# Expert stage of a gated two-layer network: 24 groups of 512 slots, or 39 groups of 256 placed by tables counted on the chip

### What does this kernel compute?

```python
N = B * T; E = router_w.shape[0]
C = max(math.ceil(CAPACITY_FACTOR * N / E), 1)          # CAPACITY_FACTOR = 1.5
chosen_e = jnp.argmax(probs, axis=-1)
pos = ...                                               # place of the row among those of its expert
kept = pos < C
buf = jnp.zeros((E, C, D)).at[chosen_e, pos_c].add(x_flat * kept[:, None])
h = jax.nn.gelu(jnp.einsum('ecd,edf->ecf', buf, w1) + b1[:, None, :], approximate=False)   # D = 256, F = 1024
eo = jnp.einsum('ecf,efd->ecd', h, w2) + b2[:, None, :]
y = eo[chosen_e, pos_c] * (chosen_p * kept)[:, None]
```

### Which lines change?

The slots are taken in groups of 256. An expert's 1,536 slots are 6 blocks of 256, and only the blocks that hold a row are computed. With 8,192 rows these are at most (8192 - 8) // 256 + 8 = 39. VectorE counts the blocks of each expert at the end of the routing and writes three tables of 39 numbers (expert, block read, block written); SyncE loads them into registers to address its transfers. If fewer blocks are needed, the rest of the 39 groups still run and are written past the slots' part or over unused blocks. All of `eo_d` is set to zero during the first attention, 12 transfers of 1 MB. Weights and biases are loaded, and the weights split, once for each group instead of once for each expert, into two raw buffers, the splits in four parts. The GELU's results have four buffers instead of two. The rounding of the odd hidden blocks is made by ScalarE. Down has three matmuls of 256 columns in place of one of 512 and one of 256, and its output needs one addition instead of two.

```diff
-    G = CAP // 3
+    G = 256
     GT = G // P
-    NG = 3
+    BLOCKS = CAP // G
+    NH = (N - E0) // G + E0
...
+            def expert_at(g):
+                return sp.value_load(expert_of[0:1, g.off:g.off + 1], min_val=0, max_val=E0 - 1) if g.off else 0
...
+            def weights(g):
+                if (g - 2).begun:
+                    sp.wait_ge(z["wh_done"].of(g - 2), z["wh_done"].at(g - 2))
+                    sp.wait_ge(z["wl_done"].of(g - 2), z["wl_done"].at(g - 2))
+                e = bass.ds(expert_at(g), 1)
+                raw = w_raws[g.parity]
+                sp.dma_start(raw[:, 0:C * F0], w1_0[e].rearrange("e p c f -> p (e c f)")).then_inc(z["w_came"].of(g), 16)
+                sp.dma_start(raw[:, C * F0:2 * C * F0], w2_0[e].rearrange("e p c f -> p (e c f)")).then_inc(z["w_came"].of(g), 16)
...
+                    if n == 0 and ZERO_PARTS <= s.off < 2 * ZERO_PARTS:
+                        part = s.off - ZERO_PARTS
+                        sp.dma_start(eo_tiles[:, part * zero_part:(part + 1) * zero_part, :],
+                                     zeros[:].unsqueeze(1).to_broadcast([P, zero_part, D])).then_inc(s_eo_zeroed, 16)
...
                     slots(At(0, 0))
+                    sp.wait_ge(s_eo_zeroed, 16 * ZERO_PARTS)
+                    sp.wait_ge(s_tables, 3)
+                    slots(At(0, 1))
...
+                    for n_g in range(NH):
+                        g = At(0, n_g)
+                        if (g + 2).within(NH):
+                            slots(g + 2)
+                            weights(g + 2)
                         sp.wait_ge(z["eo_done"].of(g), z["eo_done"].at(g))
-                        sp.dma_start(pick(eo_v, g), eo[:, g.parity]).then_inc(z["eo_stored"].of(g), 16)
+                        sp.dma_start(eo_v[bass.ds(out_at(g), 1)].rearrange("g p t d -> p (g t) d"), eo[:, g.parity])\
+                            .then_inc(z["eo_stored"].of(g), 16)
... ScalarE
-                            nc.scalar.activation(hid[:, fc % 2, :], ps[:, 4 + fc % 2, 0:G], ACT.Gelu,
-                                                 bias=b1_in[:, e.parity, fc:fc + 1]).then_inc(z["hid_done"].sem, 1)
+                            nc.scalar.activation(hid[:, fc % 4, :], ps[:, 2 + fc % 4, 0:G], ACT.Gelu,
+                                                 bias=b1_in[:, g.off % 3, fc:fc + 1]).then_inc(z["hid_done"].sem, 1)
+                            if fc % 2 == 1:
...
+                                nc.scalar.activation(hid_hi[:, fc, :], hid[:, fc % 4, :], ACT.Copy).then_inc(z["hid_hi_made"].sem, 1)
+                        if (g + 1).within(NH):
                             turned(g + 1)
-                        if t == 1 and (e + 1).within(E0):
-                            split_weights(e + 1)
+                            split_weights(g + 1)
... TensorE
+                        pe.wait_ge(z["wl_done"].of(g), z["wl_done"].at(g, PARTS // 2))
                         pe.wait_ge(z["xg_lo_done"].of(g), z["xg_lo_done"].at(g))
...
-                                    mm = pe.matmul(ps[:, 4 + fc % 2, 0:G], w_hl[:, q, w, at:at + P], xt[:, g.parity, c, :],
-                                                   start=(k == 0), stop=(k == 5))
+                                    mm = pe.matmul(ps[:, 2 + fc % 4, 0:G], w_hl[:, q, w, at:at + P],
+                                                   xt[:, q, c, :], start=(k == 0), stop=(k == 5))
...
+                        pe.wait_ge(z["wl_done"].of(g), z["wl_done"].at(g))
                         for fc in range(FC):
                             pe.wait_ge(z["hid_lo_done"].of(g), z["hid_lo_done"].at(g, fc + 1))
...
-                                pe.matmul(ps[:, i, :], hid_hi[:, fc, i * P:(i + 1) * P], w_hl[:, q, :, at:at + D],
-                                          start=(fc == 0), stop=False, skip_group_check=True)
-                                mm = pe.matmul(ps[:, i, 0:D], hid_lo[:, fc, i * P:(i + 1) * P], w_hl[:, q, 0, at:at + D],
-                                               start=False, stop=(fc == FC - 1), skip_group_check=True)
+                                for ht, w in ((hid_hi, 0), (hid_hi, 1), (hid_lo, 0)):
+                                    mm = pe.matmul(ps[:, q, i * D:(i + 1) * D], ht[:, fc, i * P:(i + 1) * P], w_hl[:, q, w, at:at + D],
+                                                   start=(fc == 0 and i == 0 and k == 0), stop=(fc == FC - 1 and k == 2), skip_group_check=True)
... VectorE
+                    def split_weights(g):
+                        if (g - 2).begun:
+                            dve.wait_ge(z["down_done"].of(g - 2), z["down_done"].at(g - 2))
+                        for k in range(PARTS):
+                            cols = slice(k * 4096 // PARTS, (k + 1) * 4096 // PARTS)
+                            dve.wait_ge(z["wh_done"].of(g), z["wh_done"].at(g, k + 1))
+                            nc.vector.tensor_tensor(w_hl[:, g.parity, 1, cols], w_raws[g.parity][:, cols], w_hl[:, g.parity, 0, cols],
+                                                    ALU.subtract).then_inc(z["wl_done"].sem, 1)
...
+                            if fc % 2 == 0:
+                                nc.vector.tensor_copy(hid_hi[:, fc, :], hid[:, fc % 4, :]).then_inc(z["hid_hi_done"].sem, 1)
+                                dve.wait_ge(z["hid_hi_done"].of(g), z["hid_hi_done"].at(g, fc // 2 + 1))
+                            else:
+                                dve.wait_ge(z["hid_hi_made"].of(g), z["hid_hi_made"].at(g, fc // 2 + 1))
+                            nc.vector.tensor_tensor(hid_lo[:, fc, :], hid[:, fc % 4, :], hid_hi[:, fc, :], ALU.subtract)\
                                 .then_inc(z["hid_lo_done"].sem, 1)
...
-                            nc.vector.tensor_tensor(eo_sum[:, i % 2, :], ps[:, i, 0:D], b2_in[:, e.parity, :], ALU.add)\
-                                .then_inc(z["eo_half"].sem, 1)
-                            dve.wait_ge(z["eo_half"].of(g), z["eo_half"].at(g, i + 1))
-                            nc.vector.tensor_tensor(eo[:, g.parity, i, :], ps[:, i, D:2 * D], eo_sum[:, i % 2, :], ALU.add)\
+                            nc.vector.tensor_tensor(eo[:, g.parity, i, :], ps[:, g.parity, i * D:(i + 1) * D], b2_in[:, g.off % 3, :], ALU.add)\
                                 .then_inc(z["eo_done"].sem, 1)
```

More of the change, by code:

```diff
@@ L110, in run_steps @@
         step(At(0, s, span))
[L113 to L129, removed]
 def flamingo_gated(nc, x, ctx_in, consts, gates, wq, wk, wv, wp, b_proj, router, w1_0, b1_0, w2_0, b2_0,
@@ L149, in flamingo_gated @@
     FAR = float(1 << 20)
-    assert S == P and C == 2 and DH == 16 and CAP % (3 * P) == 0 and B % 8 == 0
+    assert S == P and C == 2 and DH == 16 and CAP % G == 0 and B % 8 == 0
     LEAD, TAIL, WARM, SPAN = 4, (13, 6), 16, 8
@@ L154, in flamingo_gated @@
     ATTENTION_WORDS = 18432
+    QK_AT, PROB_AT = 7950, 12558
+    PARTS = 4
     ZERO_PARTS = 12
@@ L199, in flamingo_gated @@
         neg_one = cst[:, 287:288]
+        at = 288
+        group_no = cst[0:1, at:at + NH]
+        block_from = cst[0:1, at + NH:at + NH + E0 * BLOCKS].rearrange("p (e k) -> p e k", k=BLOCKS)
+        ones_below = cst[0:1, at + NH + E0 * BLOCKS:at + NH + E0 * BLOCKS + (E0 - 1) * E0].rearrange("p (e k) -> p e k", k=E0)
         ones_r = sb("ones_r", [P, P], F32R)
@@ L282, in flamingo_gated @@
         phase.close()
-        xg = psb("xg", [P, 2, GT, D])
+        xg = psb("xg", [P, 3, GT, D])
         xgt_hi = psb("xgt_hi", [P, 2, C, G], F32R)
         xgt_lo = psb("xgt_lo", [P, 2, C, G], F32R)
-        hid = psb("hid", [P, 2, G])
+        hid = psb("hid", [P, 4, G])
         hid_hi = psb("hid_hi", [P, FC, G], F32R)
+        eo = psb("eo", [P, 2, GT, D])
+        used = 3 * GT * D + 4 * C * G + 4 * G + FC * G + 2 * GT * D
+        psb("gap0", [P, QK_AT - used])
+        w_raw1 = psb("w_raw1", [P, 4096])
+        psb("gap2", [P, PROB_AT - QK_AT - 4096])
+        n_above = psb("n_above", [1, E0, BLOCKS])
+        n_blocks = psb("n_blocks", [1, E0])
+        n_unused = psb("n_unused", [1, E0 - 1])
+        n_below = psb("n_below", [1, E0 - 1, E0])
+        first_group = psb("first_group", [1, E0 - 1])
+        from_group = psb("from_group", [1, NH, E0 - 1])
+        skipped = psb("skipped", [1, NH, E0 - 1])
+        expert_f = psb("expert_f", [1, NH])
+        skips = psb("skips", [1, NH])
+        block_f = psb("block_f", [1, NH])
+        expert_of = psb("expert_of", [1, NH], I32)
+        block_of = psb("block_of", [1, NH], I32)
+        out_of = psb("out_of", [1, NH], I32)
+        tables = E0 * BLOCKS + E0 + E0 - 1 + (E0 - 1) * E0 + E0 - 1 + 2 * NH * (E0 - 1) + 6 * NH
+        psb("gap3", [P, 2048 - tables])
         hid_lo = psb("hid_lo", [P, FC, G], F32R)
[L292 to L295, removed]
+        psb("gap4", [P, ATTENTION_WORDS - PROB_AT - 2048 - FC * G])
         w_hl = psb("w_hl", [P, 2, 2, 4096], F32R)
[L297 to L300, removed]
+        w_raw0 = psb("w_raw0", [P, 4096])
```

(121 more changed lines are left out.)

47 lines of the change are left out of this document (19 added, 28 removed).

### Where does the old version spend its time?

How to read it: one execution, slowest core, us unless ns; L and a number is a source line. 1 busy time by engine, 2 the same in 40 slices (tenths; PEclk the granted TensorE clock), 3 DMA queues, 4 the chain that set the end, 5 groups by cost and what they waited for, 6 DMA issues and landing times.

```text
span 2280.4 us, 54116 instructions
## 1 busy us (share of the span) xinstructions
PE 2163.2 (95%) x18768; PEld 1805.4 (79%) x18768; DVE 1727.3 (76%) x4618; ACT 1228.6 (54%) x2527; POOL 1300.2 (57%) x2248
## 2 busy tenths in 40 slices
PE   7999999996999999999789999999899999999996
PEld 5888888885788888888677888888777777777775
DVE  5888888885565757565579888888578888888886
ACT  4766666664332323233256666666556666666663
POOL 5788878876000000000077777777478888888886
PEclk9999999998999999999989999999999999999999
DMA  6422222221222212221132222222100000000000
GB/s 234 150 67 63 63 65 67 67 64 54 91 95 77 95 38 95 77 95 38 57 129 69 70 72 76 70 70 69 50 17 29 29 29 28 28 28 28 28 24 17
DMA packets 125440, 148.70 MB, mean 65 GB/s; under 512 B 13834, under 2 KB 117522, under 8 KB 122772
## 3 DMA queue, kind: packets, MB, share of 16 engines
q1 hardware_dynamic: 119060, 128.84, 17.4%
q0 software_dynamic: 6144, 16.79, 2.3%
HBM read 86.86 MB, written 58.72 MB: 64 GB/s over the span
## 4 chain that ended last, share of the span: by engine, by line
PE 66%; DVE 12%; POOL 10%; issue 6%; DMA 3%; ACT 2%; POOLq 0%; SPq 0%; ACTq 0%; DVEq 0%
PE ps L1224 12%; PE ps L1093 9%; PE ps L1238 8%; PE ps L1078 5%; PE ps L1240 4%; PE ps L1032 4%; DVE u2g L1298 3%; PE ps L1169 3%; PE ps L1181 3%; PE ps L992 3%; PE ps L1125 2%; DVE h_st L1267 2%; PE ps L945 2%; POOL h_rs L622 2%; POOL k_rs L583 2%
## 5 line engine op out<-in xcount | busy, mean ns | idle before, releaser
L671 POOL COPY slot_in<-slot_all 128x1 int32<-128x1 int32 x64 | 12.4, 193 | 567.3 <-DMA eo_d<-eo 567.3
L916 ACT ACTIVATE hid<-ps,b_in 128x512 f32<-128x512 f32 x192 | 132.4, 690 | 361.5 <-PE ps L1224 338.7
L1367 DVE TENSOR_REDUCE nmax<-ps 128x16 f32<-128x2048 f32 x128 | 292.5, 2285 | 35.6 <-PE ps L1049 35.3
L849 ACT ACTIVATE prob_t<-ps 128x2048 f32<-128x2048 f32 x128 | 241.0, 1882 | 78.3 <-PE ps L1032 78.3
L1238 PE MATMUL ps<-w_hl,hid_hi 128*128 128x512 f32 x768 | 269.6, 394 | 0.0
L1224 PE MATMUL ps<-xgt_hi,w_hl 128*128 128x512 f32 x768 | 243.3, 393 | 1.5 <-DVE xgt_lo L1568 1.5
L992 PE MATMUL ps<-w2f,a_t 128*128 128x256 f32 x1024 | 241.8, 379 | 0.0
L992 PEld LDWEIGHTS ps<-w2f,a_t 128*128 128x128 f32 x1024 | 194.5, 190 | 27.0
L1240 PE MATMUL ps<-w_hl,hid_lo 128*128 128x256 f32 x768 | 214.9, 280 | 0.0
L761 ACT ACTIVATE z<-ps,h_rs 128x256 f32<-128x256 f32 x256 | 123.7, 563 | 165.4 <-POOL h_rs L626 165.4
L645 POOL TENSOR_TENSOR km_r<-qk,cst 128x512 fp32r<-128x512 f32 x128 | 133.8, 1045 | 131.1 <-ACT qk L839 131.0
(11 more groups left out here) (207 smaller groups left out, 6226.1 us busy)
## 6 DMA issues: line engine op xcount, KB each, us to landing
c_t<-in_ctx_in_dram SPq DMA_DIRECT2D x128, 128.0 KB
w_raw<-in_w_dram SPq DMA_DIRECT2D x16, 1024.0 KB, 7.9
x_d<-x SPq DMA_DIRECT2D x128, 128.0 KB, 2.4
slots_d<-zeros SPq DMA_DIRECT2D x12, 1024.0 KB, 6.2
xg<-slots_d SPq DMA_DIRECT2D x24, 512.0 KB, 4.6
eo_d<-eo SPq DMA_DIRECT2D x24, 512.0 KB, 3.2
x_in<-in_x_dram SPq DMA_DIRECT2D x64, 128.0 KB, 2.1
x_in<-x_d SPq DMA_DIRECT2D x64, 128.0 KB, 3.2
```

The lines of the kernel that those rows point to most:

```text
L849: nc.scalar.activation(prob_t[:].rearrange("p a k -> p (a k)"), scores.rearrange("p a k -> p (a k)"), ACT.Exp, scale=SOFT).then_inc(y["exp ...
L916: nc.scalar.activation(hid[:, fc % 2, :], ps[:, 4 + fc % 2, 0:G], ACT.Gelu, bias=b1_in[:, e.parity, fc:fc + 1]).then_inc(z["hid_done"].sem, 1)
L1367: nc.vector.tensor_reduce(nmax[:, b.parity, :, 0:4], scores.rearrange("p a (r k) -> p a r k", k=P), AX_X, ALU.max, negate=True).then_inc(y ...
```

### What were the times without the change?

| | before |
|---|---|
| time, median of 3 | 2283.8 us (2282.38 to 2287.07) |
| profiled execution: time, span | 2282.22 us, 2280.4 us |
| PE busy | 2163.2 us (95%) |
| DVE busy | 1727.3 us (76%) |
| ACT busy | 1228.6 us (54%) |
| expert stage: first row load issued to last output's addition | 571.2 to about 1131.9 us |
| TensorE's wait for the first rows of the stage | 13.0 us |
| granted clock inside the stage | 1.00 |
| DMA busy share inside the stage, 60 us windows | 0.15 to 0.27 |
| DMA while the share was 0.92 (570 to 580 us) | 340 GB/s |
| half of an expert's weights (1 MB), issue to landing | 7.9 us |

### What was predicted before the run?

TensorE was taken to bound the expert stage; 2283.8 us, less 88 for fewer slots, plus 3 for the second group's weights, less 1, gave about 2198 us, with 2184 to 2245 us for 8 in 10.

### Faster or slower?

New time over old: 0.9573, so faster.

| | before | after |
|---|---|---|
| time, median | 2283.34 us (2282.38 to 2287.07, 4 runs) | 2186.17 us (2184.33 to 2190.05, 4 runs) |
| span of the profiled execution | 2280.4 us | 2182.5 us |
| PE / DVE / ACT busy | 2163.2 / 1727.3 / 1228.6 us | 2066.9 / 1782.2 / 1413.6 us |
| bytes moved, mean rate | 148.70 MB, 65 GB/s | 226.11 MB, 104 GB/s |

The ratio of after to before is 0.9573, with a 95% interval of 0.9558 to 0.9588: 97 us less, where 86 were forecast.

The account below looks back on a forecast made before the run.

Parts of the forecast that it names:

- A group costs TensorE 11.8 us: Expert stage: 96 matmuls at 0.118 us plus four transposes; 462 us for 39 groups against 550, a gain of 88 us.
- VectorE comes near, with 10.6 us of 11.8: Expert stage: VectorE's split, remainders, roundings and additions fill 10.6 us per group; TensorE stays the limit.
- The weights for each group are hidden: Expert stage: DMA moves 2.5 MB a group, some 215 GB/s against 340 seen; two raw buffers leave time for 7.9 us landings.
- The second group's weights cost 3 us once: Stage start: they can be asked for only when the first group begins, then must be split; about 3 us, once.
- Start and end give 1 us: Stage's ends: the last output saves 1.5 us of additions; the sum counts 1 us.
- cost nothing, as forecast: Before the stage: the tables' dozen tiny operations fall mostly into the 13 us TensorE waits for the first rows.
- The strongest way to a loss: Expert stage: ScalarE, VectorE and weight loads set the pace; above 14.1 us a group it loses; chance of slower 0.06.

Follow-up runs that it names:

- change, constants 440 wide: Changed kernel, 39 groups, its table of constants widened from 431 to 440 by nine unused columns, which moves buffers allocated behind it: 2189.59 us.
- 48 groups, constants 440: Changed kernel with all 48 groups of 256 in place of 39, its table of constants 440 wide: 2284.32 us, ratio to before 1.0005.
- 48 groups, constants 447: Run with 48 groups again, its table of constants 447 wide in place of 440: 2283.31 us.
- 48 groups, weights moved back: Kernel with 48 groups, constants 440 wide, its split weights beginning 64 bytes later: 2298.19 us, ratio to before 1.0069.

### Why was the prediction right, and where its sum was off?

The main cause is the count of slots. The changed kernel computes 39 x 256 = 9,984 slots instead of 12,288, on an engine, TensorE, that is full throughout the stage. With all 48 groups of 256 computed, which are as many slots as before, and the weights placed against the rows as in the change, the kernel took 2298.2 us. The nine groups left out are thus worth 112 us; the new form at this place costs 15 us against the 2283.5 us of the kernel before, and 97 us remain. With the weights 64 bytes away the nine groups are worth 106 us (2284.3 against 2178.3), and the new form costs 1 us.

- *A group costs TensorE 11.8 us, from the 0.118 us at which matmuls of 256 columns with fresh weights start in the attention.* It measured 11.82 us, so the stage from its first matmul of up to its last output took 462.8 us against 552.0, 89 us less where 88 were forecast. The way of pricing was right: TensorE does not wait in this stage, nor among the matmuls that the price was read from. That it came out to the last digit is partly luck. The 96 matmuls took 11.47 us instead of 11.3 and the turn 0.36 instead of 0.5, and with the weights 64 bytes earlier a group takes 11.55 us.
- *VectorE comes near, with 10.6 us of 11.8, but does not set the pace; a few tenths are lost in some groups.* It is busy for 10.2 us, and after the first group no matmul of the stage waits. With all roundings of the hidden layer given to it, its busy share rose from 86% to 96%, and the kernel took 2187.8 us, the same. The part of the change that puts every other rounding on ScalarE therefore brought nothing measurable here.
- *The weights for each group are hidden; the DMA has room.* It moved 236 GB/s, where 215 were forecast, and a half of the weights landed in 6.7 us. With weights loaded and split for two groups only, which takes away 37 of the loads and splits, the kernel took 2188.2 us: they cost nothing that can be measured.
- *The second group's weights cost 3 us once.* This is the term that was wrong: they cost nothing. They were asked for at 569.1 us, 2.2 us before the first matmul of up, and ScalarE and VectorE split them from 580.3 to 586.0 us. The second group's up began at 584.8 us without a wait, since it asks for half of the split only: the first group's own up and down covered the load and that half.
- *Start and end give 1 us.* They gave 5: the ramp from the routing to the first matmul of up was 2.5 us shorter, and the last output's additions took 0.76 us instead of 3.25. Of the 2.5 us, 1.2 lie between asking for the first rows and the first transpose, and 1.3 between that and up; the first group is half as large. The tables were written from 559.1 to 562.4 us, while rows were still being scattered, and cost nothing, as forecast.
- With 2.8 us of scatter ahead of the stage and 0.8 us behind it, the 3 us of weights, the 4 us more at start and end and the 1 us more in the stage make nearly all of the 12 us between the 2198 us forecast and the 2186.2 us measured.
- *The strongest way to a loss was a group above 14.1 us, set by ScalarE, VectorE and the loads.* Nothing of it appeared. With VectorE at 96% the group still took 11.83 us.

TensorE's price per slot was not kept, though: 22.93 / 512 = 44.8 ns before, 11.82 / 256 = 46.2 ns after, 3% more. The 2,304 slots left out are 103 us at the old price, and the 9,984 computed cost 14 us more at the new one, which leaves the 89 us of the stage. About 8 us of these 14 hung on a place in memory: with nothing changed but the start of the split weights and of the raw weights and biases behind them, 64 bytes earlier, the changed kernel took 2178.3 us. The kernel before stood at the cheaper of the two places tried; with its weights 64 bytes later it took 2296.5 us. Each at the cheaper place, 48 groups of 256 take 2284.3 us and 24 of 512 take 2283.5 us, so the new form as a whole costs about 1 us: the stage itself takes 5 us longer (556.9 against 552.0), and start and end give that back.

### What carries over to other kernels?

When one engine is full in a stage, the gain of a change is the work it takes from that engine, times the pitch at which the same form of instruction already runs somewhere else in the trace. Padding is such work: smaller blocks that can be skipped pay as long as the share skipped is larger than what the smaller instructions cost more per slot (here 19% against 3%), and what a block adds on other engines is free until one of them fills up. To find out what a change of form is worth apart from what it skips, run the new form on all the work. And an unexplained 2% in the pitch of identical instructions deserves a look at the addresses.

### What did the runs show of the hardware?

The pitch of back-to-back fp32r matmuls depends on where their operands begin in SBUF. All numbers are bytes within a partition, by the compiled programs, and the place within 128 in brackets:

| kernel | rows begin | split weights begin | one group |
|---|---|---|---|
| change | 51840 (0) | 119552 (0) | 11.82 us |
| change, constants 440 wide | 51872 (32) | 119584 (32) | 11.83 us |
| change, weights moved | 51840 (0) | 119488 (64) | 11.55 us |
| 48 groups, constants 440 | 51872 (32) | 119520 (96) | 11.56 us |
| 48 groups, constants 447 | 51904 (64) | 119552 (0) | 11.56 us |
| 48 groups, weights moved back | 51872 (32) | 119584 (32) | 11.87 us |
| before, 512 columns | 53312 (64) | 127040 (64) | 22.93 us |
| before, weights moved | 53312 (64) | 127104 (0) | 23.39 us |

In groups of 256 the same place within 128 bytes is the slow one, in all six kernels; in groups of 512 it is the fast one, so this is no general rule. Nor are 64 bytes always the fast place for 256 columns: in the attention of the kernel before, the values' projection streams weights that begin at 35840 (0) over context rows that begin at 57408 (64), and its matmuls start every 0.118 us. In the two kernels with 39 groups nearly all of the difference is in up (5.70 against 5.46 us), which streams the rows over the weights. Less traffic elsewhere does not help: with some 40% of VectorE's and ScalarE's busy time and four fifths of the DMA's traffic taken away, a group still took 11.83 us. Which accesses collide stays open.

The isolated gap that the Trainium skill gives (TensorE: Matmul & The Clock Gate, "Back-to-back issue gap") is N / 2.4 + 2.5 ns at the full clock, by which an estimate is 109 ns at 256 columns. Here the matmuls in a stream, each with fresh weights at the full clock, lay 114 ns apart at best and 119 ns in the changed kernel's up.
